# Second layer of a two-layer image kernel: three orderings changed, and the results stored by GpSimd

**Profile.** How to read it: one execution, slowest core, us unless ns; L and a number is a source line. 1 busy time by engine, 2 the same in 40 slices (tenths; PEclk the granted TensorE clock), 3 DMA queues, 4 the chain that set the end, 5 groups by cost and what they waited for, 6 DMA issues and landing times. The chain is left out here.

```text
span 9907.5 us, 205121 instructions
## 1 busy us (share of the span) xinstructions
PE 9196.4 (93%) x69680; PEld 4172.8 (42%) x69680; DVE 8992.9 (91%) x8697; ACT 6596.9 (67%) x7136; POOL 1287.2 (13%) x1276
## 2 busy tenths in 40 slices
PE   6999999999999999999983999999999999999999
PEld 3444444444444444444431444444444444444443
DVE  6989989898898888988855999999999999999998
ACT  3554544455444444444421999999999999999998
POOL 0000000000000000000000332222222222222223
PEclk9999999999999999999986999999999999999999
DMA  3225655555555555554465444444444444444444
GB/s 107 68 76 156 174 150 159 154 163 168 153 155 157 163 163 154 159 163 136 134 199 179 117 119 116 117 116 116 117 115 117 116 116 117 116 117 117 116 117 103
DMA packets 719852, 1331.41 MB, mean 134 GB/s; under 512 B 106800, under 2 KB 457152, under 8 KB 719120
## 3 DMA queue, kind: packets, MB, share of 16 engines
q1 hardware_dynamic: 717392, 1322.55, 49.5%
q10 hardware_dynamic: 1792, 0.01, 0.0%
q0 software_dynamic: 64, 0.07, 0.0%
HBM read 817.67 MB, written 504.57 MB: 133 GB/s over the span
## 5 line engine op out<-in xcount | busy, mean ns | idle before, releaser
L1368 DVE SCALAR_TENSOR_TENSOR acc<-pbuf,dwc,acc 128x1024 f32<-128x1024 f32 x3072 | 3718.7, 1277 | 557.1 <-ACT acc L733 557.1
L877 PE MATMUL ps<-t0b,w 64*64 64x456 f32 x10656 | 2227.2, 547 | 379.9 <-DVE zb L1613 250.5
L877 PE MATMUL ps<-zb,w3h 64*64 64x456 f32 x10656 | 2215.0, 548 | 3.1 <-issue 3.1
L877 PE MATMUL ps<-zb,w 64*64 64x456 f32 x10656 | 2214.7, 543 | 0.0
L877 PE MATMUL ps<-t2b,w3t 64*64 64x456 f32 x10656 | 2189.4, 543 | 0.0
L1619 DVE SCALAR_TENSOR_TENSOR zb<-t1b,cur,zb 128x1368 f32<-128x1368 f32 x888 | 1776.2, 2000 | 0.0
L877 PEld LDWEIGHTS ps<-t0b,w 64*64 64x64 f32 x10656 | 829.0, 132 | 1630.0 <-issue 1607.3
L825 ACT ACTIVATE t2b<-ps,cur 128x1368 f32<-128x1368 f32 x888 | 1244.7, 1402 | 374.2 <-PE ps L877 372.2
L1613 DVE SCALAR_TENSOR_TENSOR zb<-xr,cur,ps 128x1368 f32<-128x1368 f32 x888 | 1448.7, 1631 | 42.1 <-PE ps L877 22.6
L809 ACT ACTIVATE t0b<-xr,cur 128x1368 f32<-128x1368 f32 x888 | 1346.5, 1516 | 72.4 <-POOL w3t L599 72.4
L877 PEld LDWEIGHTS ps<-zb,w 64*64 64x64 f32 x10656 | 873.7, 133 | 1095.8 <-issue 1094.3
(11 more groups left out here) (184 smaller groups left out, 10161.3 us busy)
## 6 DMA issues: line engine op xcount, KB each, us to landing
xr<-x_scratch SPq DMA_DIRECT2D x740, 342.0 KB, 4.9
x_scratch<-yxa SPq DMA_DIRECT2D x110, 1536.0 KB, 5.8
x_scratch<-yxb SPq DMA_DIRECT2D x220, 384.0 KB, 8.0
sxa<-in_x_dram SPq DMA_DIRECT2D x128, 512.0 KB, 5.3
v_scratch<-acc SPq DMA_DIRECT2D x512, 128.0 KB, 2.6
yxa<-in_x_dram SPq DMA_DIRECT2D x128, 512.0 KB, 6.4
va<-v_scratch SPq DMA_DIRECT2D x128, 512.0 KB, 7.4
xd<-x_scratch SPq DMA_DIRECT2D x740, 85.5 KB
```

The source lines that it names most:

```text
L877: return nc.tensor.matmul(o, l, r, start=start, stop=stop, **kw)
L1368: nc.vector.scalar_tensor_tensor(out=a, in0=pbuf[:, s, t, dy:dy + RB, dx:dx + W], scalar=dwc[:, t, TAPS[n]:TAPS[n] + 1], in1=a, op0=ALU.mu ...
```

**Starting point.**

| | before |
|---|---|
| time, median of 3 (us) | 9870.15 |
| profiled execution (us) | 9909.37 |
| its span (us) | 9907.5 |
| TensorE matmul busy, of the span | 93% |
| VectorE busy | 91% |
| ScalarE busy | 67% |
| GpSimd busy | 13% |
| `h1` (L1619), 888 times: busy us, mean ns | 1776.2, 2000 |
| `dif` (L605), 444 times: busy us, mean ns | 518.5, 1168 |

**Task.**

```python
def _logits_cumulative(logits, ms, bs, fs):          # widths 1, 3, 3, 3, 1
    for i in range(4):
        logits = jnp.einsum('cof,cfn->con', jax.nn.softplus(ms[i]), logits) + bs[i]
        if i < 3:
            logits = logits + jnp.tanh(fs[i]) * jnp.tanh(logits)
    return logits
...
lower = _logits_cumulative(xq - 0.5, ms, bs, fs)
upper = _logits_cumulative(xq + 0.5, ms, bs, fs)
sign = jax.lax.stop_gradient(-jnp.sign(lower + upper))
likelihood = jnp.abs(jax.nn.sigmoid(sign * upper) - jax.nn.sigmoid(sign * lower))
likelihood = low_bound(likelihood)                   # max(., 1e-6)
...
x = x + _L1_conv_ref(_gn(x), ...)
```

**Modification.** GpSimd's `fin` also waits until VectorE has done the first-side `h1` of three iterations later. ScalarE runs the next iteration's `t0` ahead of the second sigmoid. SyncE issues the `xd` load ahead of the `xr` load, with its own wait for `res_all`. The stores of `res` go from SyncE's queue to GpSimd's, each after the next iteration's `fin`.

```diff
@@ SyncE: group() (store() is taken out of this block)
+                    if place(gi, gp, it - 3) is not None and it - 3 < NIT:
+                        if place(gi, gp, it - 5) is not None:
+                            sp.wait_ge(res_all, n - 4)
+                            sp.nop(nofuse=True)
+                        r, i = row_at(it - 3)
+                        load_xd(r, i, 1 - it % 2)
                     if place(gi, gp, it + 2) is not None and it < NIT:
                         r, i = row_at(it + 2)
                         if not (static and gi == 0 and it == 0):
                             sp.wait_ge(z1_done, n * 2)
                         load_xr(r, i % NIT)
-                    if place(gi, gp, it - 5) is not None:
-                        r, i = row_at(it - 5)
-                        sp.wait_ge(res_all, n - 4)
-                        store(r, i, 1 - it % 2)
-                    if place(gi, gp, it - 3) is not None and it - 3 < NIT:
-                        r, i = row_at(it - 3)
-                        load_xd(r, i, 1 - it % 2)
@@ GpSimd
             def fin(gi, it):
                 m = gi * NIT + it
                 pool.wait_ge(sig_done, m * 2 + 2)
+                if not isinstance(m, int) or m + 3 < NG * NIT:
+                    pool.wait_ge(h1_done, m * 2 + 7)
                 ge(pool, lik_done, m)
...
+            def store(row, it, s):
+                for h in range(2):
+                    px = (1 - h) * HPX + it * SW
+                    if it < NIT - 1:
+                        for r, n in ((0, 16), (16, 5)):
+                            dst = bass.AP(out.tensor, start_of(row * NPX + (r * NPX + px)), [[NPX, n], [REG, 3], [1, SW]])
+                            pool.dma_start(dst, res[64 * h + 3 * r:64 * h + 3 * (r + n), s, :]).then_inc(res_stored[s], 16)
+                    else:
+                        for i in range(3):
...
+                            pool.dma_start(dst, res[64 * h + i:64 * h + 3 * G:3, s, 0:w]).then_inc(res_stored[s], 16)
+
+            def store_of(gi, it):
+                static = isinstance(gi, int)
+                pool.wait_ge(res_all, gi * NIT + (it + 1))
+                pool.nop(nofuse=True)
+                store(min(gi * G, LASTROW) if static else pool.snap(gi * G), it, it % 2)
 
             def group(gi, gp):
...
                     fin(gi - 1, NIT - 1)
+                    store_of(gi - 1, NIT - 2)
                 if not (isinstance(gi, int) and gi == NG - 1):
                     prepare(gi + 1, 1 - gp)
                 for it in range(NIT - 1):
                     fin(gi, it)
+                    if it > 0:
+                        store_of(gi, it - 1)
+                    elif not (isinstance(gi, int) and gi == 0):
+                        store_of(gi - 1, NIT - 1)
@@ ScalarE: body()
-                if fin3:
-                    fin_sigmoid(n - 3, 1, 1 - par)
                 if wn is not None:
...
                     t0(n + 1, 0, i % 3, xr_count(gi + (it + 1) // NIT, i), wn)
+                if fin3:
+                    fin_sigmoid(n - 3, 1, 1 - par)
```

More of the change, by code:

```diff
@@ L503, in load_xd @@
                             sp.dma_start(xd[64 * h + i:64 * h + 3 * G:3, s, 0:w], src).then_inc(xd_loaded[s], 16)
[L505 to L517, removed]
             def group(gi, gp):
@@ L608, in fin, with start_of @@
                 nc.gpsimd.tensor_tensor(lik[:, :], dif[:, :], neq[:, it % 2, :], ALU.mult).then_inc(lik_done, 1)
+            def start_of(off):
+                return off if isinstance(off, int) else pool.snap(off)
+            def store(row, it, s):
[7 more added lines that the diff above has]
+                        for i in range(3):
+                            w = SW if i < 2 else LASTW
+                            dst = bass.AP(out.tensor, start_of(row * NPX + (px + i * REG)), [[NPX, G], [1, w]])
+                            pool.dma_start(dst, res[64 * h + i:64 * h + 3 * G:3, s, 0:w]).then_inc(res_stored[s], 16)
[4 more added lines that the diff above has]
+                store(min(gi * G, LASTROW) if static else pool.snap(gi * G), it, it % 2)
             def group(gi, gp):
@@ L620, in group @@
                     fin(gi, it)
+                    if it > 0:
+                        store_of(gi, it - 1)
+                    elif not (isinstance(gi, int) and gi == 0):
+                        store_of(gi - 1, NIT - 1)
             groups(pool, group)
             fin(NG - 1, NIT - 1)
+            store_of(NG - 1, NIT - 2)
+            store_of(NG - 1, NIT - 1)
         @block.scalar
```

**Predicted.** VectorE, busy 100.58 of 101 us, was taken to bound the second layer at 10.11 us an iteration. A fall to 9.43 us, 0.68 x 444 = 302 us less, gave 9568 us, range 9500 to 9720.

**Effect.** New time over old: 0.9697, so faster.

| | before | after |
|---|---|---|
| time, median (us) | 9873.86 (4 runs, 9862.78 to 9888.78) | 9576.54 (4 runs, 9572.88 to 9577.45) |
| profiled execution (us) | 9909.37 | 9576.15 |
| TensorE, VectorE, ScalarE busy in 5500 to 9300 us (us) | 3566.6, 3780.8, 3486.2 | 3800.0, 3783.1, 3771.0 |
| one iteration there (us): 3800 / half the `h1` | 3800 / 378.5 = 10.04 | 3800 / 409.5 = 9.28 |

The ratio is 0.9697, 95% interval 0.968 to 0.9714: 297 us less, and 9568 were forecast.

A forecast was written before the change was run, and what follows sets the result against it.

The forecast's parts named there:

- VectorE is full, and one h1 of two is held up by GpSimd's mask: Second layer: VectorE busy 100.58 of 101 us; the h1 under GpSimd's mask steps 2.38 us, the other 1.56.
- The new wait keeps GpSimd off h1, and brings the gain: GpSimd's difference and mask start behind h1, taking 0.82 us off each VectorE iteration, to 9.29 us.
- SyncE's order and ScalarE's order only move slack: The reordering on SyncE and ScalarE was given no share of the 302 us gain.
- Waits between the three full engines leave 9.43 us: VectorE, TensorE (9.48 us busy) and ScalarE (9.26) stand within 0.2 us; waits make the iteration 9.43 us, not 9.29.
- 302 us in all: Second layer: 0.68 us less in each of 444 iterations, 302 us off the kernel's time.
- GpSimd can carry the stores: Four more GpSimd issues an iteration cost 2.5 us beside 2.4 us of arithmetic, far under 9.4.
- the case in which a store's issue costs 2 us: Rival: GpSimd needs 11.6 us an iteration, its mask falls back onto h1, about 10,530 us; chance of slower overall 0.13.

**Why the prediction was right in the time, and wrong in a step.**

The forecast was 9568 us and 9576.54 were measured, from 9873.86. What it said of VectorE held; what it said of the other engines' queues did not, and its sizes missed in opposite directions, so that the closeness of the time is in part luck.

**The cause.** The second layer's iteration fell from 10.04 to 9.28 us (mean, 5500 to 9300 us of each trace) because three limits, stacked closely on one another, were all taken below VectorE's own 9.28 us. Each was put back into the changed kernel by itself:

- GpSimd's arithmetic (the difference of the two sigmoids, then the mask) starting ahead of `h1` (VectorE's t1b-times-factor sum, two in an iteration). Before, one of the two took 1.63 us and the other about 2.4, and VectorE, busy 3780.8 us of 3800, set the pace. The size of this limit was tested with more than the kernel's own work: with a multiply of 2.58 us, whose result nobody reads, started 1.5 us ahead of `h1`, the changed kernel takes 10006.6 us.
- SyncE's queue. With the stores back on it, and all else as changed, the kernel takes 9775.8 us; SyncE then needs 58.78 us for a group of six iterations, 9.80 each, and never waits for an engine.
- A loop between ScalarE and TensorE. With the second sigmoid again ahead of the next `t0` (the first tanh stage, for which TensorE waits), the kernel takes 9784.2 us; the loop is 9.73 us long, 0.48 of it the sigmoid.

So the two smaller parts are worth 199 and 208 us where the rest is in place, which cannot be added: either alone leaves the iteration at 9.74 to 9.77 us. ScalarE's new order does two things: it takes the sigmoid out of that loop, and it makes GpSimd's difference start later than `h1`. The new wait is not needed: the change without it takes 9579.4 us. Nor does it help once the stores are moved and ScalarE's order is the old one: with only the stores moved the kernel before takes 9784.6 us, and with the stores moved, the wait and SyncE's load order 9784.2 us. Both have the same two waits of the loop in each of their 390 iterations.

**Step by step.**

- *VectorE is full, and one h1 of two is held up by GpSimd's mask.* Right. Both `h1` take 1.64 us after it, and VectorE's iteration is 9.29 us, as worked out.
- *The new wait keeps GpSimd off h1, and brings the gain.* The first holds, the second does not. In the changed kernel the difference does wait for `h1` (1703.6 us, 406 times). But the wait alone, which frees `h1` (mean 1637 ns), gives 78 us of about 300, 9804.1 us; and without the wait ScalarE's order makes the sigmoid so late that `h1` has begun, and the difference waits behind it (1.82 us instead of 1.16).
- *SyncE's order and ScalarE's order only move slack.* This is the step that failed. It read the slack of the kernel before, at 10.04 us, where both have some (SyncE's queue waited 74.2 us in 3800), and not at the 9.4 us that was forecast. ScalarE was judged by its busy time (9.26 us), not by the loop it closes with TensorE (9.73): putting its order back costs 208 us. SyncE's queue had been left out of the sum altogether, though it needs about 9.8 us an iteration with the stores on it: putting them back costs 199 us. With ScalarE's order as it was, and all other parts of the change in place, the time is 9784.2 us, outside the forecast range of 9500 to 9720. The time came out only because both parts were in the change. Whether the order of SyncE's two loads matters by itself, no run shows.
- *Waits between the three full engines leave 9.43 us.* Too much: the iteration is 9.28 us, VectorE's own, and the trace has only 4.4 us of waits between ScalarE and TensorE in 3800 us. That is (9.43 - 9.28) x 444 = 67 us to the good. The 9.48 us that the forecast gave TensorE, above its own 9.43, is busy time with overlapping ends; from start to start its 24 steps of 0.38 us take about 9.2 us, and so they fit.
- *302 us in all.* The starting point made up for that. The sum set out from 10.11 us, one pair of rows, where the mean of that trace is 10.04: 31 us too much. 302 + 67 - 31 is 338, and the profiled executions do differ by 333 us, which is (10.04 - 9.28) x 444 = 337. But the profiled execution before (9909.4 us) lies 35 us above the median, and the medians differ by 297. So errors of 67 us one way and of 31 and 35 us the other nearly cancelled.
- *GpSimd can carry the stores.* Right: four issues take 2.21 us (2.5 forecast), not the 8 us of the case in which a store's issue costs 2 us, and GpSimd is busy 54.2 of 101 us.

The Trainium skill, "SBUF — State Buffer", section "Who interferes with whom", says that a VectorE instruction with two SBUF inputs contends with a GpSimd instruction that reads SBUF, and that issue order decides who blocks. The traces agree in both directions: `h1` (t1b and zb) took 2.51 us behind a GpSimd multiply that had started first, and 1.64 us when it was first itself, while GpSimd's operation then took 1.66 to 2.38 us instead of 1.16. The same section says that a VectorE instruction with at most one SBUF input, outside the 2-port performance modes, does not contend; `z1` (VectorE's other sum, of xr and PSUM) kept 1.64 us beside the same multiply, which started 0.05 us after it and ended 0.99 us after it, so neither held the other.

Open: why, with only the stores moved, the difference starts 0.58 us ahead of `h1` and not 1.38, so that it and not the mask meets `h1` (2.02 us instead of about 2.4); whether these two patterns are what scatters the kernel before by 1%; and what ScalarE's order alone, or SyncE's load order alone, would bring to the kernel before.

**What to carry to other kernels.**

When a full engine is about to get shorter, work out every other queue and every closed loop at the new pace, issue queues included: the longest comes next, and it may lie 0.3 us below the present one. Take a queue's need over the whole repeating group, with its gaps and its odd iteration, and a loop's length from a trace by following one dependency round until it comes back, since an engine's busy time shows neither. Before adding a wait, see whether the order already does its work. Where VectorE and GpSimd share operands in SBUF, it is enough that the critical one starts first; a change of order elsewhere can do that as well as a wait.

**What the runs showed of the hardware.**

- The block between VectorE and GpSimd goes by who starts first. An `h1` behind a GpSimd operation ends a fixed time after it: 4.69 - 3.25 = 1.44 us in the kernel before (8002.23 + 2.46 against 8002.09 + 1.16), 1.43 us with the long multiply, and 1.44 us with only the stores moved (8003.53 against 8002.09), where the two overlapped by 1.02, 1.08 and 0.58 us. The other way round, a GpSimd operation on 128x456 that came second ended 1.01 to 1.04 us after `h1`, in four kernels.
- GpSimd's issue of transfers did not slow VectorE in the changed kernel: four issues of 2.21 us in all ran over an `h1` of 1.64 us, and cost 0.55 us each, where SyncE's four stores of the same shape took 3.4 us, 0.85 each.
- An overlap of the same two instruction streams had two lasting patterns in one and the same execution of the kernel before: one costing `h1` 0.8 us, with 10.04 us an iteration, and one 0.4 us, with 9.72. GpSimd's difference started 1.38 us ahead of `h1` in the first and 0.58 in the second.
